# A quantised last layer: weights and inputs prepared in the attention ahead of it, and both products laid out anew

**Profile.** How to read it: one execution, slowest core, us unless ns; L and a number is a source line. 1 busy time by engine, 2 the same in 40 slices (tenths; PEclk the granted TensorE clock), 3 DMA queues, 4 the chain that set the end, 5 groups by cost and what they waited for, 6 DMA issues and landing times.

```text
span 1676.0 us, 24009 instructions
## 1 busy us (share of the span) xinstructions
PE 1443.2 (86%) x7932; PEld 1100.3 (66%) x7932; DVE 1085.9 (65%) x2380; ACT 839.2 (50%) x1572; POOL 378.1 (23%) x288
## 2 busy tenths in 40 slices
PE   6799969999998799787888998998997986899565
PEld 5677857888877699665336555555665864889433
DVE  4688866665666577623665757657545566788776
ACT  1466643222212556323977986876882103344274
POOL 1344344223220455410010000000000000555302
PEclk9899979999999899988999999999998998899877
DMA  7433120000000200130000000000000010000001
GB/s 247 152 76 76 30 101 1 1 1 0 0 0 1 74 1 0 59 123 1 1 1 0 1 1 1 1 0 1 1 1 1 1 54 1 1 0 0 1 0 50
DMA packets 33382, 44.48 MB, mean 27 GB/s; under 512 B 11779, under 2 KB 29317, under 8 KB 30742
## 3 DMA queue, kind: packets, MB, share of 16 engines
q1 hardware_dynamic: 33302, 43.44, 7.8%
HBM read 41.34 MB, written 2.10 MB: 26 GB/s over the span
## 4 chain that ended last, share of the span: by engine, by line
PE 45%; issue 22%; DVE 20%; ACT 8%; POOL 5%; DVEq 1%; DMA 0%; POOLq 0%; ACTq 0%; SPq 0%
PE psum L276 8%; PE psum L278 7%; PE psum L277 7%; PE psum L1740 4%; PE psum L1789 4%; POOL f_h_lo L1299 3%; PE psum L1719 3%; PE psum L641 2%; DVE a_sm L706 2%; PE psum L494 2%; PE psum L486 1%; DVE a_sc L750 1%; ACT a_ring L1830 1%; PE psum L659 1%; ACT a_pr L898 1%
## 5 line engine op out<-in xcount | busy, mean ns | idle before, releaser
L1837 ACT ACTIVATE a_ring<-a_fT,a_txt 128x512 f32<-128x512 f32 x306 | 194.2, 711 | 2.8 <-PE psum L1740 2.8
L2020 DVE TENSOR_SCALAR a_ring<-a_fT,a_txt 128x512 f32<-128x512 f32 x310 | 128.7, 482 | 86.6 <-PE psum L1740 86.3
L1830 ACT ACTIVATE a_ring<-a_ring 128x2048 f32<-128x2048 f32 (+1 forms) x80 | 146.8, 1853 | 33.2 <-DVE a_ring L2020 32.8
L1740 PE MATMUL psum<-a_ring,a_wide 128*32 128x512 f32 x1232 | 153.6, 602 | 8.1 <-ACT a_ring L1830 5.7
L921 POOL TENSOR_TENSOR a_pr<-a_pr,a_rs 128x1232 f32<-128x1232 f32 x48 | 108.1, 2252 | 206.4 <-DVE a_rs L710 206.4
L1886 POOL TENSOR_TENSOR rstd<-ve,mhalf 128x4 f32<-128x4 f32 x12 | 13.0, 1086 | 551.8 <-DVE ve L1975 551.8
L276 PE MATMUL psum<-a_A,a_lnT 128*128 (+2 forms) x288 | 115.0, 399 | 22.8 <-DVE a_lnT_lo L761 21.4
L839 ACT ACTIVATE a_pT<-psum 128x512 fp32r<-128x512 f32 (+1 forms) x144 | 65.3, 487 | 112.4 <-PE psum L641 111.9
L1789 PE MATMUL psum<-f_wd,m_h 128*128 128x256 f32 x512 | 121.1, 379 | 0.3 <-DVE x L2100 0.2
L1789 PEld LDWEIGHTS psum<-f_wd,m_h 128*128 128x128 f32 x512 | 96.8, 189 | 16.4 <-issue 0.6
L277 PE MATMUL psum<-a_A_lo,a_lnT 128*128 (+2 forms) x288 | 103.8, 360 | 0.0
(11 more groups left out here) (325 smaller groups left out, 3764.7 us busy)
## 6 DMA issues: line engine op xcount, KB each, us to landing
a_fs<-in_fside SPq DMA_DIRECT2D x8, 1232.0 KB, 6.5
a_mk<-in_mask SPq DMA_DIRECT2D x4, 616.0 KB, 8.9
a_wk<-in_a_Wk SPq DMA_DIRECT2D x2, 1024.0 KB, 5.0
a_wv<-in_a_Wv SPq DMA_DIRECT2D x2, 1024.0 KB, 7.2
a_wqT<-in_a_WqT SPq DMA_DIRECT2D x2, 1024.0 KB, 9.4
a_wo<-in_a_Wo SPq DMA_DIRECT2D x2, 1024.0 KB, 10.9
x<-in_x SPq DMA_DIRECT2D x2, 1024.0 KB, 13.4
f_wg<-in_f_wg SPq DMA_DIRECT2D x1, 2048.0 KB, 8.4
```

The lines of the kernel that those rows point to most:

```text
L1740: ins = eng.matmul(bank(RHO)[32 * q:32 * q + 32], wide[:, e, 31 - r:63 - r], ring[i % RING][:, q, :], start=k == 0, stop=r == last and e = ...
L1830: eng.activation(to[:, 0:len(ts), :], to[:, 0:len(ts), :], ACT.Tanh).then_inc(tanh_done, 1)
L1837: ins = eng.activation(to[:, q, :], fT[c % 2][:, e, :], ACT.Tanh, bias=txt[:, e, col:col + 1])
L2020: ins = eng.tensor_scalar(ring[i % RING][:, q, :], fT[c % 2][:, e, :], txt[:, e, col:col + 1], None, ALU.add)
```

**Starting point.**

| | before |
|---|---|
| median of 3 runs | 1678.68 us (1678.39 to 1682.38) |
| the profiled execution | 1678.17 us, span 1676.0 us |
| busy: TensorE | 1443.2 us (86%) |
| busy: VectorE | 1085.9 us (65%) |
| busy: ScalarE | 839.2 us (50%) |
| busy: GpSimd | 378.1 us (23%) |
| mean granted TensorE clock | 0.94 |

**Reference program.**

```python
def quant_act_uint8(x):
    s = jnp.maximum(jnp.max(x), EPS) / 255.0          # one maximum over all of x
    return jnp.clip(jnp.round(x / s), 0.0, 255.0) * s, s
def quant_weight_int8_perchannel(w):
    s = jnp.maximum(jnp.max(jnp.abs(w), axis=1, keepdims=True), EPS) / 127.0
    return jnp.clip(jnp.round(w / s), -128.0, 127.0) * s, s[:, 0]
def quant_linear(x, w, b):
    xq, s_in = quant_act_uint8(x)
    wq, s_w = quant_weight_int8_perchannel(w)
    bq = jnp.round(b / (s_in * s_w)) * (s_in * s_w)
    return jnp.einsum('btd,fd->btf', xq, wq) + bq
# x + quant_linear(relu(quant_linear(relu(layernorm(x)), w1, b1)), w2, b2)
# x (2, 1024, 256), w1 (1024, 256), w2 (256, 1024)
```

**Patch.** The quantised layer loses its opening. In the attention ahead of it the scales of the weights are finished on VectorE while its folded matrices are made, ScalarE scales the weights in the pipeline's first five iterations, VectorE rounds them in the seventh and eighth, and TensorE turns them in the drained iterations at the end. Each tile, once its x is final, is also normalised there (VectorE, GpSimd, ScalarE) and reduced to a row maximum, for which the pipeline gets two more iterations. In the layer itself ScalarE makes half of the scaled inputs; the first product goes by the 128-row groups of h, with ScalarE's eviction and VectorE's maximum over 2048 columns at once (1024 in the first and last group). The second product has the weights as the stationary side and gives the output turned; ScalarE applies scale and bias, TensorE turns it back in fp32, and VectorE adds it to x out of PSUM. The row of scales and biases that TensorE built, and GpSimd's additions of the bias, are gone.

The diff, cut to its new code (the code that it replaces is in the listing above; eight columns of indent are taken off):

```diff
...
+        if early:
+            for k, (top, low) in enumerate(((s1, i1), (s2, i2))):
+                eng.wait_ge(extremes_taken, 2 * k + 2)
+                eng.scalar_tensor_tensor(out=top[:], in0=low[:], scalar=-1.0, in1=top[:], op0=ALU.mult, op1=ALU.max).then_inc(f3_sems["scales"], 1)
+                eng.wait_ge(f3_sems["scales"], 3 * k + 1)
+                eng.tensor_scalar(top[:], top[:], 1e-8, 1.0 / 127.0, ALU.max, ALU.mult).then_inc(f3_sems["scales"], 1)
+                eng.wait_ge(f3_sems["scales"], 3 * k + 2)
+                eng.reciprocal(low[:], top[:]).then_inc(f3_sems["scales"], 1)
...
+    LEAD = 8 if early else 6
+    if early:
...
+            def turn_weights(half):
+                if half == 0:
+                    eng.wait_ge(q3["wq_done"], 1)
+                    eng.wait_ge(s["sc_freed"], 3 * (T0 + NT - 1) + 2)
+                    for kt in range(KT):
+                        for f in range(NF3):
+                            ins = eng.transpose(banks_b16(kt, P * f, P), f3["q1"][:, f, P * kt:P * kt + P], identb[:])
+                        ins.then_inc(q3["wT_ready"], 1)
+                else:
+                    eng.wait_ge(q3["wq_done"], 2)
+                    eng.wait_ge(s["sc_freed"], 3 * (T0 + NT))
+                    eng.wait_ge(s["lnT_lo_taken"], T0 + NT)
+                    for k in range(2):
+                        for f4 in range(4):
+                            f = 4 * k + f4
+                            for kt in range(KT):
+                                ins = eng.transpose(banks_b16((2, 7)[k], D * f4 + P * kt, P), f3["q2"][:, kt, P * f:P * f + P], identb[:])
+                        ins.then_inc(q3["wT_ready"], 1)
+            if early and isinstance(t, int) and t in (NT + 1, NT + 2):
+                turn_weights(t - NT - 1)
...
+        pipeline(eng, NT, LEAD, 2, body)
...
+                if early:
+                    eng.wait_ge(s["x_added"], T0 + T + 1)
+                    eng.memset(spare[:], 0.0)
+                    eng.bn_stats(stats3[:, i, :], xt).then_inc(q3["stats"], 1)
...
+            def output_statistics():
...
+                T, i = t - 6, u
+                eng.wait_ge(q3["stats"], 3 * T + 1)
+                if has_before(T, 2):
+                    eng.wait_ge(q3["mean"], T - 1)
+                    eng.wait_ge(q3["rstd"], T - 1)
+                eng.memset(spare[:], 0.0)
+                eng.bn_aggr(mv3[:, i, :], stats3[:, i, :]).then_inc(q3["stats"], 1)
+                eng.wait_ge(q3["stats"], 3 * T + 2)
+                eng.tensor_scalar(ve3[:, i:i + 1], mv3[:, i, 1:2], EPS, None, ALU.add).then_inc(q3["stats"], 1)
+            def row_maximum():
...
+                T = t - 8
+                eng.wait_ge(q3["ln_done"], T + 1)
+                eng.tensor_reduce(f3["row_max"][:, bass.ds(T, 1)], f3["lnx"][:, bass.ds(T, 1), :].rearrange("p a n -> p (a n)"), AX, ALU.max).then_inc(q3["row_maxed"], 1)
+            def round_weights(k):
+                eng.wait_ge(q3["scaled"], k + 1)
+                eng.tensor_scalar((f3["q1"], f3["q2"])[k][:], (w1, w2)[k][:], ROUND, None, ALU.subtract).then_inc(q3["wq_done"], 1)
...
+                if early:
+                    output_statistics()
+                    row_maximum()
+                    if isinstance(t, int) and t in (6, 7):
+                        round_weights(t - 6)
...
+        pipeline(eng, NT, LEAD, 2, body)
...
+            def normalise_output():
...
+                T, i = t - 6, u
+                eng.wait_ge(q3["mean"], T + 1)
+                if has_before(T, 2):
+                    eng.wait_ge(q3["ln_done"], T - 1)
+                eng.activation(centred3[i][:], x[:, bass.ds(T, 1), :].rearrange("p a n -> p (a n)"), ACT.Identity,
+                               bias=mean3[:, i:i + 1]).then_inc(q3["centred"], 1)
+                eng.wait_ge(q3["rstd"], T + 1)
+                eng.wait_ge(q3["centred"], T + 1)
+                eng.activation(f3["lnx"][:, bass.ds(T, 1), :].rearrange("p a n -> p (a n)"), centred3[i][:], ACT.Relu,
+                               scale=rstd3[:, i:i + 1]).then_inc(q3["ln_done"], 1)
+            def scale_weights(k, tiles):
+                w, inverse, nt = ((w1, i1, NF3), (w2, i2, KT))[k]
+                eng.wait_ge(q3["scales"], 3 * (k + 1))
+                for tile in tiles:
+                    ins = eng.activation(w[:, tile, :], w[:, tile, :], ACT.Identity, bias=rounder[:], scale=inverse[:, tile:tile + 1])
+                if tile == nt - 1:
+                    ins.then_inc(q3["scaled"], 1)
+            if early:
+                normalise_output()
+                if isinstance(t, int) and t < 5:
+                    scale_weights(*((0, (0, 1)), (0, (2, 3, 4)), (0, (5, 6, 7)), (1, (0,)), (1, (1,)))[t])
+                if isinstance(t, int) and t in (NT + 1, NT + 2):
+                    for k in range(2):
+                        half = t - NT - 1
+                        eng.wait_ge(q3["wT_ready"], 2 * half + k + 1)
+                        if half == 0:
+                            eng.activation(f3["q1T"][:, k, :], banks_b16(k, 0, 1024), ACT.Copy).then_inc(q3["wT_taken"], 1)
+                        else:
+                            eng.activation(f3["q2T"][:, 4 * k:4 * (k + 1), :].rearrange("p f n -> p (f n)"), banks_b16((2, 7)[k], 0, 1024),
+                                           ACT.Copy).then_inc(q3["wT_taken"], 1)
...
+        pipeline(eng, NT, LEAD, 2, body)
...
+            if early and live(t, 6, NT):
+                T, i = t - 6, u
+                eng.wait_ge(q3["stats"], 3 * T + 3)
+                if has_before(T, 2):
+                    eng.wait_ge(q3["ln_done"], T - 1)
+                eng.tensor_tensor(mean3[:, i:i + 1], mv3[:, i, 0:1], minus_one[:], ALU.mult).then_inc(q3["mean"], 1)
+                eng.tensor_tensor(rstd3[:, i:i + 1], ve3[:, i:i + 1], mhalf[:, 0:1], ALU.pow).then_inc(q3["rstd"], 1)
...
+    NP = NF // 2
+    PIECES = [(0, 0, 2), (0, 2, 4)] + [(f, 0, NC) for f in range(1, NF - 1)] + [(NF - 1, 0, 2), (NF - 1, 2, 4)]
...
+    def scale_and_bias(eng, done, sc, w_scale, x_scale, tmp, b, bi):
...
+        for ins in (lambda: eng.tensor_scalar(sc[:], w_scale[:], x_scale, None, ALU.mult),
+                    lambda: eng.reciprocal(tmp[:], sc[:]),
+                    lambda: eng.tensor_tensor(tmp[:], tmp[:], b[:], ALU.mult),
+                    lambda: eng.tensor_scalar(tmp[:], tmp[:], ROUND, None, ALU.add),
+                    lambda: eng.tensor_scalar(tmp[:], tmp[:], ROUND, None, ALU.subtract),
+                    lambda: eng.tensor_tensor(bi[:], tmp[:], sc[:], ALU.mult)):
+            ins().then_inc(done, 1)
...
+            eng.wait_ge(done, k)
+    def pool_maxima(eng):
+        eng.wait_ge(x_scaled, 1)
+        eng.partition_all_reduce(mall[:, 0:1], mxx[:], P, bass.bass_isa.ReduceOp.max).then_inc(maxed, 1)
+        eng.wait_ge(h_scaled, 1)
+        eng.partition_all_reduce(mall[:, 1:2], mh1[:], P, bass.bass_isa.ReduceOp.max).then_inc(maxed, 1)
...
+    def dve_inputs(eng):
+        eng.wait_ge(f3_sems["row_maxed"], NT)
+        eng.tensor_reduce(mxx[:], f3["row_max"][:], AX, ALU.max).then_inc(x_scaled, 1)
...
+        eng.tensor_scalar(sx[:, 0:1], mall[:, 0:1], 1e-8, 1.0 / 255.0, ALU.max, ALU.mult).then_inc(x_scaled, 1)
+        eng.wait_ge(x_scaled, 2)
+        eng.reciprocal(ix[:, 0:1], sx[:, 0:1]).then_inc(x_scaled, 1)
+        eng.wait_ge(x_scaled, 3)
...
+            if c < 2:
+                eng.tensor_scalar(qx[c][:], lnx[:, CT * c:CT * (c + 1), :], ix[:, 0:1], ROUND, ALU.mult, ALU.add).then_inc(qx_steps, 1)
+                eng.wait_ge(qx_steps, c + 1)
+            else:
+                eng.wait_ge(qx_far, c - 1)
+            eng.tensor_scalar(qxb[:, CT * c:CT * (c + 1), :], qx[c][:], ROUND + 255.0, ROUND, ALU.min, ALU.subtract).then_inc(qx_done, 1)
+        scale_and_bias(eng, biased1, sc1, s1, sx[:, 0:1], tmp1, b1, bi1)
...
+    def act_inputs(eng):
+        eng.wait_ge(x_scaled, 3)
+        for c in range(2, NC):
+            eng.activation(qx[c][:], lnx[:, CT * c:CT * (c + 1), :], ACT.Identity, bias=rounder[:], scale=ix[:, 0:1]).then_inc(qx_far, 1)
+        for c in range(NC):
+            eng.wait_ge(qxT_ready, c + 1)
+            eng.activation(qxT[:, :, columns(c)], banks_b16(4 + c, 0, KT * CN).rearrange("p (k n) -> p k n", k=KT), ACT.Copy).then_inc(qxT_taken, 1)
...
+    def pe_p1(eng):
+        def turn(c):
...
+                    ins = eng.transpose(banks_b16(4 + c, CN * kt + P * q, P), qxb[:, CT * c + q, P * kt:P * kt + P], identb[:])
+            ins.then_inc(qxT_ready, 1)
+        def product(f, c):
+            for kt in range(KT):
+                ins = eng.matmul(bank(NC * (f % 2) + c), q1T[:, kt, P * f:P * f + P], qxT[:, kt, columns(c)], start=kt == 0, stop=kt == KT - 1)
+            if any((f, c + 1) == (pf, c1) for pf, c0, c1 in PIECES):
+                ins.then_inc(p1_ready, 1)
+        eng.wait_ge(f3_sems["wT_taken"], 4)
+        turn(0)
...
+            if c + 1 < NC:
```

(193 more changed lines are left out.)

130 lines of the change are left out of this document (28 added, 102 removed).

**After the run.** New time over old: 0.9948, so faster.

| | before | after |
|---|---|---|
| median | 1678.39 us (7 runs, 1676.41 to 1682.38) | 1670.05 us (7 runs, 1666.34 to 1672.77) |
| ratio | | 0.9948, 95% interval 0.9937 to 0.9958 |
| the profiled execution | 1678.17 us, span 1676.0 us | 1671.65 us, span 1669.9 us |
| busy TensorE, VectorE, ScalarE, GpSimd | 1443, 1086, 839, 378 us | 1438, 1066, 851, 376 us |

The change makes the kernel faster by 8.3 us. Forecast were 29 us less and a time of 1650 us, with a range of 1636 to 1665 us; the time lies above it.

A forecast was written before the change was run, and what follows sets the result against it. It took VectorE's queue to bound the attention's loop and first product, and engine busy time the second product. Terms: 10 - 18.5 - 7.5 - 13 = -29 us, giving 1650 us, range 1636 to 1665.

The forecast's parts named there:

- The attention was to grow by 10 us: Last attention: row maximum and small instructions, some 0.8 us for eight to ten tiles, plus two weight roundings: 10 us more.
- what is left of VectorE is small gaps between instructions, so work added to its queue lengthens the loop: Last attention's loop: VectorE is busy 17.9 of 20 us, so some 0.8 us added per tile lengthens it.
- From the last addition to the first product: Opening of the quantised layer: 30.6 us falls to about 12 (last tile's normalising, barrier, scale, first chunk), 18.5 saved.
- The first product: Quantised layer, to the first rounding of h: 29.1 us falls to 21.5, paced by VectorE's maxima, 7.5 saved.
- start and scale: First product: what comes on top of 17.8 us of VectorE maxima, making 21.5 us together.
- The second product: Kernel's last product, 1634.91 to 1672.87 us before: four chunks, start and tail give 25 us, 13 saved.
- near 5 us a chunk for ScalarE: Second product: three roundings of 1.23 us and two output tiles of about 0.6; VectorE as much, TensorE some 4.5.
- The strongest way to end slower: Attention's ScalarE waits 2 us per tile, over 30 in all; low-clock products, 8 us a chunk; about 1690 us; slower 0.03.

**Why the prediction was right or wrong.**

**The main cause of the small gain (8.3 us measured, 29 forecast) is a code load on GpSimd that moved from where nobody waits to the head of the kernel: without it the changed kernel took 1656.0 us instead of 1670.1.** The prediction looked only at the last attention and the quantised layer, and took everything ahead of them as fixed; this is the step that failed, a term counted as nothing that measured 14.5 us. The change drops GpSimd's additions of the bias, which were its last work, and the maximum across partitions became the last. In the kernel before, the way back from that maximum to ordinary operations fell beside the second product, and the additions were done (at 1646.9 us) before VectorE's first addition that needs one of them (at 1650.8):

```profile
1636.31 10.60 POOL L2396 TENSOR_TENSOR x<-x,f_row 128x1024 f32<-128x1024 f32 x4 [6.68 <-issue]
```

In the kernel after it falls to the next execution: GpSimd keeps the code it ran last from one execution to the next. The kernel after began with a gap of 10.2 us before the first reciprocal root of layer 0, with no releaser in the trace; with one 128x1 power instruction behind the last maximum, the gap was gone. The kernel before, with one more such maximum at its end, got a gap of 11.7 us and took 1693.4 us instead of 1678.0. The Trainium skill, GPSIMD Engine Reference, section Instruction dispatch, has this load: the first call of freshly loaded code costs about 6 us, and no instruction of the profile shows it. The traces agree within the kernel (idle times of 5.9 to 7.3 us ahead of the first instruction of the other kind) and show 10.2 to 11.7 us at its head. That the head's load depends on GpSimd's last work, and so on the execution before, was shown by these two runs, in both directions.

**With the load go some 4 us more than it lasts.** In layer 2, code that the change doesn't touch, a piece took 12.8 us instead of 8.8, at a granted clock of 0.50 (1.2 GHz) instead of 1.00. The low clock there was in all four traces that were read with the gap in layer 0, and in none of the three without it. So it comes with the gap; by what mechanism was not tried. Other stretches at half clock moved as well, which cost or gave back 1 to 3 us each: the kernel after has one where the last attention's loop drains, and the kernel with the power instruction has none there; it has one of 10 us at 495 us, where the kernel after has 3 us.

**The attention was to grow by 10 us and grew by 9.1, but not where it was put.** The step "what is left of VectorE is small gaps between instructions, so work added to its queue lengthens the loop" is wrong for the most part: the gaps took most of the work. In the full loop a tile takes 9.08 us instead of 8.85, for some 0.8 us of added VectorE work, and the row maximum computed twice (0.41 us more) cost 0.13. That is 1.7 us over the loop. Some 2.7 us go with the two roundings of the weights (1.7 us each), and 4.7 us to the drain of the loop, which was counted with nothing. Of these, 2.8 us come with the low clock: in the kernel with the power instruction, which runs the same work there at a granted clock of 1.00, the last four steps took 23.5 us, in the kernel after (0.78) 26.3, and before the change 21.6. About 1.9 us are left. In the drain ScalarE copies the turned weights (1.94 us) ahead of the next tile's transposed probabilities:

```profile
1590.02 1.94 ACT L987 ACTIVATE f_q2T<-psum 128x1024 bf16<-128x1024 bf16 x2 [1.47 <-PE psum L707]
1591.85 1.09 ACT L921 ACTIVATE a_pT<-psum 128x512 fp32r<-128x512 f32 x2
```

Whether the 1.9 us are these copies was not tried. That the size came out near was luck: 10 us forecast, 9.1 measured, and 7.1 in the kernel with the power instruction.

**From the last addition to the first product, 18.5 us less were forecast and 17.2 measured.** The mechanism was right: the weights, the normalising of 16 tiles and the maximum over all of x are gone from the path. What was left out is the load of the cross-partition maximum's code, of which 4.8 us are exposed. In the kernel before the cross-partition maximum came 6.7 us after the last power instruction and started 0.1 us after its input was there: the normalising and the 4.4 us maximum gave time enough for the same load. By taking those away the change laid it bare. With both cross-partition maxima replaced by an ordinary instruction, the wait fell from 5.1 us, in the kernel with the power instruction, to 0.6, and the whole stretch was 8.1 us. The prediction counted 12 us for it, without the load; that 13.4 came out near is partly luck, since the other steps had been counted about 4 us too long.

**The first product: 7.5 us less forecast, 3.9 measured.** The 2048-wide maximum takes 2.28 us (2.2 was taken), and VectorE paces it, with 1.0 us of idle time in six of them. Ten maxima, four of them half as wide, ran from 1617.52 to 1636.34, 18.8 us where 17.8 were taken. The term that was too small is the rest, start and scale, taken at 3.7 us: from the first product to the first maximum are 5.3 us (1612.21 to 1617.52), in which the other chunks are turned and copied, and from the last one to the first rounding 1.1.

**The second product: 13 us less forecast, 8.6 measured.** The step that failed counts near 5 us a chunk for ScalarE, as much for VectorE and some 4.5 for TensorE, and takes the busiest engine for the period. The period is 6.17 us, a ring in which each step waits for the one before: output to SBUF, rounding on ScalarE, on VectorE, product, turning back, product, and output again. With the output taken one rounding later the period was 5.46 us and the stretch 3.2 us shorter. The saving of 8.6 us is at the upper end: in three further traces with the same second product it was 7.3 to 7.7 us.

In sum, 20.6 of the 29 us came where they were sought, and 14.5 were lost at a place where nobody looked. The strongest way to end slower (ScalarE held up in every tile for 30 us in all, and products at the low clock, with 8 us a chunk) did not happen: the attention grew by 9.1 us, TensorE was at half clock for about the first 5 us of the second product, and a chunk took 6.17 us. Without the load at the head, the change takes the kernel to 1656 us, inside the range, but still 6 us above the forecast, by the terms above.

**What to carry to other kernels.**

An engine's last work can be part of the first work of the next execution: before an instruction is added or dropped at a kernel's end, see what state it leaves. On GpSimd, end with the kind of operation that the kernel starts with, and put changes between kinds where something else is waited for. When a stage is sped up, compare the stages ahead of it as well: a shift in unchanged code is the first thing to look for when the expected gain is not there. And for a pipelined stage, add up the ring of waits, not only each engine's busy time: a busy time counted as 5 us a chunk stood under a period of 6.17. Where two traces of the same work differ by a few microseconds in one stretch, compare the granted clock there before reading the difference as the cost of an instruction.

**What the hardware showed that was not expected.**

- GpSimd's change between ordinary operations and the cross-partition maximum takes 5.9 to 7.3 us inside the kernel, in both directions, and 10.2 to 11.7 us at its head; it shows as idle time "issue" ahead of the first instruction of the new kind. The memory sets ahead of it run without delay. Whether the longer gap at the head comes from the weight loads that start with it was not tried.
- One extra instruction of 0.38 us whose result nothing uses made the kernel before slower by 15.4 us.
- A delay of 10 us in layer 0 came with 10 us at half clock in layer 2, some 800 us later, and with 4 us more time there.
